# A two-layer graph convolution with residual and layer norm: the first stage's work dealt out anew over the engines, and squared differences summed on ScalarE in the second

**Trace summary.** The page is one execution under the profiler, slowest core; times in us unless marked ns, Lnnn a source line. Parts: engine busy times, 40 slices in busy tenths (PEclk is TensorE's granted clock), DMA queues, the critical chain, the costliest instruction groups (busy, mean ns, idle before and its releaser), DMA issues.

```text
span 2553.1 us, 53977 instructions
## 1 busy us (share of the span) xinstructions
PE 2411.3 (94%) x14252; PEld 2025.2 (79%) x14252; DVE 2318.2 (91%) x5410; ACT 1806.3 (71%) x3962; POOL 1742.9 (68%) x1606
## 2 busy tenths in 40 slices
PE   1699999999999999999999999789999999999997
PEld 1488888888888788888888887568888888888886
DVE  6799999999998899999999998669999999999998
ACT  0488989998988899889998987545444444444444
POOL 3476777777777677776777776547777777777775
PEclk9899999999999999999999999899999999999999
DMA  6397666555666755666555655345555555554442
GB/s 115 96 254 220 188 183 190 184 181 187 185 184 178 170 182 181 189 184 189 184 181 184 187 185 166 119 127 153 152 150 151 148 148 147 147 147 142 136 126 60
DMA packets 229635, 419.88 MB, mean 164 GB/s; under 512 B 48628, under 2 KB 153204, under 8 KB 229308
## 3 DMA queue, kind: packets, MB, share of 16 engines
q1 hardware_dynamic: 177516, 323.17, 37.2%
q0 software_dynamic: 51200, 94.10, 18.1%
q10 hardware_dynamic: 864, 2.01, 0.6%
HBM read 248.41 MB, written 181.85 MB: 169 GB/s over the span
## 4 chain that ended last, share of the span: by engine, by line
DVE 28%; issue 27%; ACT 20%; PE 20%; DMA 2%; DVEq 1%; ACTq 1%; SPq 0%; POOLq 0%; POOL 0%
DVE st_d L818 10%; PE psum L1261 7%; ACT zg L669 7%; ACT xt_hi L653 6%; PE psum L1294 4%; DVE work L979 3%; ACT ht_hi L641 3%; ACT xt L652 3%; DVE mv_d L829 2%; DVE work L985 2%; PE psum L1285 2%; PE psum L1149 2%; DVE work L966 1%; DVE zg L807 1%; DVE ht_lo L797 1%
## 5 line engine op out<-in xcount | busy, mean ns | idle before, releaser
L520 POOL TENSOR_TENSOR xt_lo<-xt,xt_hi 128x512 fp32r<-128x512 f32 x392 | 510.8, 1323 | 336.5 <-ACT xt_hi L653 336.5
L979 DVE SCALAR_TENSOR_TENSOR work<-work,psum 128x1024 f32<-128x1024 f32 x400 | 486.1, 1215 | 11.7 <-issue 10.8
L985 DVE TENSOR_REDUCE work<-work 128x256 f32<-128x1024 f32 x400 | 486.3, 1216 | 7.0
L1138 PE MATMUL psum<-root_hi,ht_lo 128*128 128x256 f32 x1568 | 437.1, 279 | 0.0
L1138 PE MATMUL psum<-root_lo,ht_hi 128*128 128x256 f32 x1568 | 437.0, 279 | 0.0
L1138 PE MATMUL psum<-root_hi,ht_hi 128*128 128x256 f32 x1568 | 436.8, 279 | 0.0
L669 ACT ACTIVATE zg<-zg,nb_d,rs_d 128x256 f32<-128x256 f32 (+1 forms) x784 | 410.1, 613 | 1.3 <-DVE nb_d L837 1.3
L1261 PE MATMUL psum<-root_sb,work 128*128 128x256 f32 x1600 | 380.5, 381 | 4.3 <-ACT work L749 4.3
L807 DVE TENSOR_TENSOR zg<-psum,xg 128x512 f32<-128x512 f32 x392 | 269.9, 689 | 93.8 <-PE psum L1138 74.2
L641 ACT ACTIVATE ht_hi<-psum 128x512 fp32r<-128x512 f32 x392 | 233.9, 597 | 136.1 <-PE psum L1122 88.4
L1261 PEld LDWEIGHTS psum<-root_sb,work 128*128 128x128 f32 x1600 | 289.7, 191 | 35.9 <-ACT work L749 4.6
(11 more groups left out here) (122 smaller groups left out, 5256.2 us busy)
## 6 DMA issues: line engine op xcount, KB each, us to landing
xg<-in_x SPq DMA_DIRECT2D x195, 512.0 KB, 5.6
out_y<-zg SPq DMA_DIRECT2D x195, 512.0 KB
src_rows<-work SPq DMA_DIRECT2D x200, 128.0 KB, 4.2
agg<-work SPq DMA_DIRECT2D x200, 128.0 KB
work<-src_rows SPq DMA_DIRECT2D x200, 128.0 KB, 2.1
work<-agg SPq DMA_DIRECT2D x200, 128.0 KB, 2.1
trow<-typ_slots SPq DMA_DIRECT2D x16, 600.0 KB, 5.4
work<-in_x,src_sb POOLq DMA_INDIRECT x200, 5.4
```

The costliest lines, as they stand in the source:

```text
L520: nc.gpsimd.tensor_tensor(xt_lo[:, b, k, 0:4 * m], xt[:, k, 0:4 * m], xt_hi[:, b, k, 0:4 * m].bitcast(F32), ALU.subtract).then_inc(xt_spli ...
L979: nc.vector.scalar_tensor_tensor(out_ap, four, scalar, w_ap, op, ALU.mult).then_inc(e.prod, 1)
L985: nc.vector.tensor_reduce(msg[:, b, :].rearrange("p (b o) -> p o b", o=4), prod[:, b, :].rearrange("p (o b i) -> p o b i", o=4, i=4), AX.X ...
L1138: last = nc.tensor.matmul(psum[0:m, ZB, a * D:(a + 1) * D], part[:, j, t * m:(t + 1) * m], root[:, j, :], start=False, stop=(a == 1 and j ...
```

**Timings so far.**

| what | value |
|---|---|
| median of 3 runs | 2556.03 us (2555.18 to 2558.66) |
| the profiled execution | 2555.01 us, span 2553.1 us |
| PE busy (matmul) | 2411.3 us, 94% |
| DVE busy | 2318.2 us, 91% |
| ACT busy | 1806.3 us, 71% |
| POOL busy | 1742.9 us, 68% |
| chain that ended last | DVE 28%, issue 27%, ACT 20%, PE 20% |

**Reference program.**

```python
def rgcn_layer(x, src, dst, edge_type, W, root, bias):
    out = x @ root + bias
    for r in range(16):
        mask = edge_type == r
        s = segment_sum(x[src] * mask[:, None], dst, N)
        cnt = segment_sum(mask, dst, N)
        h = s / maximum(cnt, 1.0)[:, None]
        out += einsum('nbi,bio->nbo', h.reshape(N, 64, 4), W[r]).reshape(N, 256)
    return out

h = relu(rgcn_layer(x, src, dst, edge_type_16, W1, root1, bias1))
y = layernorm(x + rgcn_layer(h, src, dst, edge_type_16, W2, root2, bias2))
```

**Change tried.** First stage:

- The low part of the transposed `x` is formed by VectorE straight from PSUM; GpSimd formed it from a float32 copy that ScalarE made, and that copy is gone.
- The sum of the four products of a message is formed by GpSimd in two additions; VectorE formed it in one reduction.
- The second layer's bias is written into PSUM by ScalarE (`seed_z`); TensorE added it with a matmul.
- The relu's rows (`ht_hi`, `ht_lo`) have two buffers, the rows of the output `zg` three instead of two.
- Standard deviation, reciprocal and normalisation of a group run during the next group's step, the sum of a chunk's messages too. The loop is unrolled by 12 groups, not 4, and the loads and seeds ahead of it are changed accordingly.

Second stage:

- VectorE's addition of `x` also accumulates the row's sum, a small operation turns it into minus the mean, and ScalarE sums the squares of the differences from the mean. `bn_stats` and `bn_aggr` are gone.

```diff
-A_IT = (SINGLE - A_PRO) // 4
+A_UN = 12
+A_IT = (SINGLE - A_PRO) // A_UN
...
-        ht_hi, ht_lo = (sb(s, [P, 2, G], F32R) for s in ("ht_hi", "ht_lo"))
+        ht_hi, ht_lo = (sb(s, [P, 2, 2, G], F32R) for s in ("ht_hi", "ht_lo"))
-        zg = sb("zg", [P, 2, 4, D])
-        xt = sb("xt", [P, 2, G])
+        zg = sb("zg", [P, 3, 4, D])
...
@@ gpsimd @@
-            def low_x(g, k, m=P):
-                pool.wait_ge(xt_copied, g.times(2, 1 + k))
-                nc.gpsimd.tensor_tensor(xt_lo[:, b, k, 0:4 * m], xt[:, k, 0:4 * m],
-                                        xt_hi[:, b, k, 0:4 * m].bitcast(F32), ALU.subtract).then_inc(xt_split, 1)
+            def add_halves(n):
+                four = prod[:, n.at % 2, :].rearrange("p (k i) -> p k i", i=4)
+                pool.wait_ge(ea.prod, n.at + 1)
+                nc.gpsimd.tensor_tensor(four[:, :, 0:2], four[:, :, 0:2], four[:, :, 2:4],
+                                        ALU.add).then_inc(ea.half, 1)
+            def add_pairs(n):
+                b = n.at % 2
+                four = prod[:, b, :].rearrange("p (o b i) -> p o b i", o=4, i=4)
+                pool.wait_ge(ea.half, n.at + 1)
+                if n.at >= 2:
+                    pool.wait_ge(ea.agg, n.at - 1)
+                nc.gpsimd.tensor_tensor(msg[:, b, :].rearrange("p (b o) -> p o b", o=4), four[:, :, :, 0],
+                                        four[:, :, :, 1], ALU.add).then_inc(ea.red, 1)
...
-                while slots_done < min(2 * NCH, 2 * (k + 1) if k < SINGLE else 2 * SINGLE + 4 * (k + 1 - SINGLE)):
+                while slots_done < min(2 * NCH, 2 * (k + 1) + (k + 1) // 6):
...
@@ scalar @@
-            def xt_copy(g, k, m=P):
-                nc.scalar.copy(xt[:, k, 0:4 * m], psum[:, XT[k], 0:4 * m])
+            def high_x(g, k, m=P):
                 nc.scalar.copy(xt_hi[:, b, k, 0:4 * m], psum[:, XT[k], 0:4 * m]).then_inc(xt_copied, 1)
+            def seed_z(g, q, m=P):
+                if q or g.at > 0:
+                    act.wait_ge(z_added, g.times(2, q))
+                else:
+                    act.wait_ge(opened, 3)
+                nc.scalar.copy(psum[0:m, ZB, :].rearrange("p (a d) -> p a d", a=2),
+                               b2_seed[0:m, :].unsqueeze(1).broadcast_to([m, 2, D])).then_inc(z_seeded, 1)
             def seed(g, j, m=P):
-                nc.scalar.activation(psum[:, HT[j], 0:4 * m], ones_r[:, 0:4 * m].bitcast(F32), ACT.Copy,
-                                     scale=b1_cols[:, j:j + 1]).then_inc(seeded, 1)
+                nc.scalar.copy(psum[:, HT[j], 0:4 * m],
+                               b1_cols[:, j:j + 1].broadcast_to([P, 4 * m])).then_inc(seeded, 1)
...
+            def step(g, ns, late):
+                before, g1, g2, g3 = g.plus(-1), g.plus(1), g.plus(2), g.plus(3)
+                seed(g1, 1, size(g1))
+                deviation(before, size(before))
+                seed_z(g, 1, size(g))
+                relu(g1, 0, size(g1))
+                normalise(before, 0, size(before))
+                carry_rows(late[0])
+                normalise(before, 1, size(before))
+                relu(g1, 1, size(g1))
+                seed_z(g1, 0, size(g1))
+                aggregate_copy(late[0])
+                seed(g2, 0, size(g2))
+                high_x(g3, 0, size(g3))
+                high_x(g3, 1, size(g3))
...
@@ vector @@
+            def low_x(g, k, m=P):
+                dve.wait_ge(xt_copied, g.times(2, 1 + k))
+                nc.vector.tensor_tensor(xt_lo[:, b, k, 0:4 * m], psum[:, XT[k], 0:4 * m],
+                                        xt_hi[:, b, k, 0:4 * m].bitcast(F32), ALU.subtract).then_inc(xt_split, 1)
...
+            def step(g, ns, late):
+                add_x(g, 0, size(g))
+                inverse(before, size(before))
+                statistics(g, 0, size(g))
+                scaled_mean(before, size(before))
+                low_x(g2, 0, size(g2))
+                low_x(g2, 1, size(g2))
+                low_h(g1, 0, size(g1))
+                add_x(g, 1, size(g))
+                chunk_messages(ns[0])
+                low_h(g1, 1, size(g1))
+                statistics(g, 1, size(g))
+                moments(g, size(g))
+                suffix_matrix(ea, ns[0])
...
@@ tensor @@
             def layer2(g, q, m=P):
-                nc.tensor.matmul(psum[0:m, ZB, :], ones_r[:, 0:m], b2_rows[:, :, :].rearrange("p a d -> p (a d)"),
-                                 start=True, stop=False)
+                pe.wait_ge(z_seeded, g.times(2, 1 + q))
...
@@ second stage @@
+            def p_squares(n):
+                nc.scalar.activation(squares[:, :], ze[:, q, :], ACT.Square, bias=minus_e[:, b:b + 1],
+                                     accum_out=square_e[:, b:b + 1]).then_inc(p_square, 1)
...
-                nc.vector.tensor_tensor(ze[:, q, :], psum[:, Z2[n.at % 2], 0:D], xd[:, q, :], ALU.add).then_inc(p_z, 1)
+                nc.vector.scalar_tensor_tensor(ze[:, q, :], psum[:, Z2[n.at % 2], 0:D], 1.0, xd[:, q, :], ALU.mult,
+                                               ALU.add, accum_out=total_e[:, b:b + 1]).then_inc(p_z, 1)
-                nc.vector.bn_stats(st_e[:, b, :], ze[:, q, :]).then_inc(p_st, 1)
-                nc.vector.bn_aggr(mv_e[:, b, :], st_e[:, b, :]).then_inc(p_mv, 1)
```

More of the change, by code:

```diff
@@ L171, in program @@
         slot_ix = sb("slot_ix", [P, NCH], I32)
-        st_e = sb("st_e", [P, 2, 6])
-        mv_e = sb("mv_e", [P, 2, 2])
-        sd_e, rs_e, nb_e = (sb(s, [P, 2]) for s in ("sd_e", "rs_e", "nb_e"))
+        total_e, minus_e, square_e, sd_e, rs_e, nb_e = (
+            sb(s, [P, 2]) for s in ("total_e", "minus_e", "square_e", "sd_e", "rs_e", "nb_e"))
+        squares = sb("squares", [P, D], BF16)
         work = sb("work", [P, WORK])
@@ L259, in __init__ @@
                 self.prod = sem(f"{ph}_prod")
+                self.half = sem(f"{ph}_half")
                 self.red = sem(f"{ph}_red")
@@ L268, in program @@
         p_xd, p_y_out = sems("p_xd", 8), sems("p_y_out", 8)
-        (p_tx, p_txc, p_m1, p_hadd, p_t2, p_t2c, p_m2, p_z, p_st, p_mv, p_sd, p_rs, p_nb, p_y) = (
-            sem(f"p_{s}") for s in ("tx", "txc", "m1", "hadd", "t2", "t2c", "m2", "z", "st", "mv", "sd", "rs", "nb",
+        (p_tx, p_txc, p_m1, p_hadd, p_t2, p_t2c, p_m2, p_z, p_minus, p_square, p_sd, p_rs, p_nb, p_y) = (
+            sem(f"p_{s}") for s in ("tx", "txc", "m1", "hadd", "t2", "t2c", "m2", "z", "minus", "square", "sd", "rs", "nb",
                                     "y"))
-        LD_CONST, LD_LATE = 4 * 16, 9 * 16
+        LD_CONST, LD_LATE = 6 * 16, 7 * 16
         def col(tensor, n):
@@ L333, in y_store @@
                 sp.wait_ge(y_done, g.times(1, 1))
-                sp.dma_start(group(y, g.n) if m == P else tail(y), zg[0:m, g.at % 2]).then_inc(y_out[g.at % 2], 16)
+                sp.dma_start(group(y, g.n) if m == P else tail(y), zg[0:m, g.at % 3]).then_inc(y_out[g.at % 3], 16)
             def x_load(g, m=P):
@@ L360, in step @@
                     x_load(g4, size(g4))
+                for n in late:
+                    agg_store(n)
                 if g.i is None and g.at == NG + 1 - ALONE:
-                    agg_store(Idx(NCH - 1))
                     first_loads()
@@ L456, in _ @@
             p_slots(sp, ((0, later_loads),))
-            sp.wait_ge(y_out[0], 16 * ((NG + 2) // 2))
-            sp.wait_ge(y_out[1], 16 * ((NG + 1) // 2))
+            for r in range(3):
+                sp.wait_ge(y_out[r], 16 * ((NG - r) // 3 + 1))
             for r in range(8):
@@ L623, in _ @@
                 if k == SCATTER_LAG:
-                    pool.wait_ge(y_out[0], 16 * ((NG + 2) // 2))
-                    pool.wait_ge(y_out[1], 16 * ((NG + 1) // 2))
+                    for r in range(3):
+                        pool.wait_ge(y_out[r], 16 * ((NG - r) // 3 + 1))
                 if k >= SCATTER_LAG:
@@ L664, in deviation, with normalise @@
                                      bias=eps_col[0:m, :]).then_inc(sd_done, 1)
-            def normalise(g, m=P):
+            def normalise(g, q, m=P):
                 act.wait_ge(nb_done, g.times(1, 1))
-                for t in range(4):
-                    last = nc.scalar.activation(zg[0:m, g.at % 2, t, :], zg[0:m, g.at % 2, t, :],
+                for t in (2 * q, 2 * q + 1):
+                    last = nc.scalar.activation(zg[0:m, g.at % 3, t, :], zg[0:m, g.at % 3, t, :],
                                                 ACT.Identity, bias=nb_d[0:m, t:t + 1], scale=rs_d[0:m, t:t + 1])
-                last.then_inc(y_done, 1)
+                if q:
+                    last.then_inc(y_done, 1)
             def aggregate_copy(n):
@@ L687, in carry_rows @@
                 nc.scalar.copy(msg[0:2, n.at % 2, :], source).then_inc(ea.carry, 1)
-            def step(g, ns):
-                g1, g2, g3 = g.plus(1), g.plus(2), g.plus(3)
+            def step(g, ns, late):
+                before, g1, g2, g3 = g.plus(-1), g.plus(1), g.plus(2), g.plus(3)
```

(149 more changed lines are left out.)

139 lines of the change are left out of this document (57 added, 82 removed).

**Outcome.** The kernel now needs 0.74% less time.

The changed kernel takes 2539.03 us (median of 4 runs, 2534.36 to 2539.42), the kernel before 2555.61 us beside it. The ratio is 0.9926, with a 95% interval of 0.9912 to 0.9941: faster by 0.7%, some 17 us, where 65 us had been forecast. The profiled execution spans 2536.9 us, against 2553.1 us before.

What follows compares the result with a forecast made beforehand. The prediction took TensorE and VectorE, plus small waits, to bound the first stage and nearly full TensorE the second; 55 us and 10 us off gave 2556 - 65 = 2491 us, range 2450 to 2545 us in 8 cases of 10.

Steps and rivals of the forecast that it cites:

- 55 us off the first stage: First stage: about 7.6 us a group instead of 7.88, 0.28 us less in each of 196 groups, 55 us.
- 10 us off the second: Second stage: 0.05 us a chunk, 10 us, as TensorE keeps all its work and has only 8 idle us in 700.
- startup changes by little: Start of the kernel: little change expected, no size given.
- The rival that was given for a slower kernel: First stage: VectorE idles 0.63 us beside 7.41 us of work, 8.04 us a group, kernel near 2578 us; slower given 0.09.
- the limits of TensorE and VectorE: First stage: TensorE's floor about 7.4 us a group, VectorE's work 7.41 us; with small waits about 7.6 us.
- the two bias matmuls: First stage, TensorE: two matmuls a group go, 443 ns each, about half counted for overlap, 0.45 us a group.
- 0.69 us had been taken: First stage, VectorE: each of two new differences costs like its 0.69 us additions from PSUM, 1.38 us together.
- GpSimd has room: First stage, GpSimd: two 1.295 us subtractions give way to additions estimated at 1.3 and 0.7 us, with room left.

**Why the prediction was wrong.**

**The main cause of the measured outcome.** The changed kernel's first-stage loop is unrolled by 12 groups instead of 4, and VectorE's part of it is 378 instructions. After each of its 13 jumps back VectorE stands idle for about 3 us or more; ScalarE and TensorE wait behind it, and behind 11 of the 13 TensorE runs a few us at half its clock. Packets in the instruction queue at the jumps (two within 7 us of the one looked at, none in a whole pass of a kernel that does not stall) suggest that instructions are fetched again meanwhile; which ones they carry, no view shows.

Three pairs of runs price this and leave only the length of the body. The changed kernel with 4 groups in the loop and four buffers for the output rows took 2457.0 us, with 12 groups and the same four buffers 2514.4 us: the unrolling alone costs 57 us. The changed kernel itself, with 12 groups and three buffers, took 2539.0 us, so that it lies 82 us above the kernel with 4 groups, nearly all of it in groups 15 to 183 (1349.4 us against 1268.2). The 25 us between 57 and 82 came with three buffers instead of four, in kernels that both stall; three buffers without a stall were not run, and 16 of the 25 us also went when VectorE's loop was only moved to another place in its program (2523.0 us). Last, in the kernel before, unrolled by 12, 48 tiny memsets in VectorE's body (388 instructions instead of 340) raised the time from 2549.8 to 2620.4 us, 7 us of it by work (0.04 us in each of 168 groups) and the rest by long groups after the jumps.

**The step that failed.** The prediction summed two terms, 55 us off the first stage and 10 us off the second, and "startup changes by little". The unrolling by 12 stood in the diff and was given no term at all. It was the largest one, with the other sign: +57 us for the unrolling at equal buffers, +81 us in the loop as the change was made. The rival that was given for a slower kernel, VectorE's idle 0.63 us a group staying beside longer work, did not happen either: with 4 groups in the loop, and so without the stall, VectorE is busy 489.67 of 500 us. That 2539 us lies inside the range of 2450 to 2545 us is luck: two terms that the sum did not have, the stall and the last groups below, went against each other.

**The first stage's groups.** Expected: the limits of TensorE and VectorE, 7.6 us a group instead of 7.88, that is 0.28 us less. Undisturbed groups went from 7.80 us in the mean to 7.52 us for most of those in the changed kernel, and to 7.50 us in the mean with 4 groups in the loop: 0.28 to 0.30 us. The reasons given fit the records: the two bias matmuls are gone; the low part of x costs VectorE 681 ns where 0.69 us had been taken; GpSimd has room, 305.67 of 500 us busy. No run took these parts apart. In the loop as a whole, without the stall, the gain is 52 us (1320.5 to 1268.2).

**The last groups.** No term stood for them either. Seven groups near the end of the first stage take two chunks each. Most of them took 14.2 to 15.5 us before and take 9.8 us now, which with the groups around them is 36 us less (137.3 to 101.0 for groups 183 to 195). It is what turned the loop's loss of 29 us into a kernel that is faster. GpSimd's new pace, which leaves no slot gathers for them, is not the reason: put into the kernel before alone it gave 2551.2 us against 2552.6 us, and these groups did not shorten. In the trace of the kernel before, the matmul that sums a chunk (L1160) waits for the row that ScalarE carries over from the chunk before it, and the second half of the group's own product stands behind it in TensorE's list; in the changed kernel a chunk is summed one group later, behind other work. This matmul's waits from 1580 to 1680 us (in total, times, longest), before and changed:

```profile
PE psum L1160 <- ACT work L687: 26.5, 7, 3.9
PE psum L1191 <- ACT work L692: 7.2, 7, 1.4
```

That the order is the reason was read from the traces and not tried.

**The second stage.** Expected: 0.05 us a chunk, 10 us, since TensorE keeps its work and has 8 idle us in 700. Measured: 8.8 us (860.9 to 852.1). VectorE's busy time fell from 684.21 to 653.12 us in 700, and TensorE still fills 695.00: what left VectorE was not at the limit, as forecast.

**The sum.** Before to changed, by spans: +28.9 in the loop, -36.3 in the last groups, -8.8 in the second stage, +0.1 at the start: -16.2 us together, where 65 us had been forecast. With 4 groups in the loop and so without the stall it is -97.9 us. Those 2457 us too lie within 2450 to 2545, but 34 us below the 2491 us that were named; the last groups, for which there was no term, give 36 us, about as much.

Open: where between 340 instructions, which do not stall, and 378, which do, the limit lies, and what sets it; why the last groups are shorter; and why the stalling kernels differ among each other (2539.0 us, 2523.0 us with VectorE's loop moved, 2514.4 us with a fourth output buffer).

**What to carry to other kernels.**

A diff that changes how often a loop is unrolled has a term of its own: count the instructions of the longest bodies on each engine, register and semaphore instructions with them, and compare with bodies that the trace shows to return without a gap. Here an engine close to the limit stalled at the return, the others waited with it, and TensorE mostly paid again by its clock. In a profile it shows as idle time released by "issue" at the first operation of the body, at even distances, with packets in the instruction queue; a mean over a long stretch hides it, the time from group to group shows it at once.

**What the runs showed of the hardware.**

- VectorE jumped back over bodies of 116, 130, 254 and 340 instructions without a stall (0.24 to 0.27 us from the jump to the next instruction where the body was 340), and stalled at each of its 13 returns at 378 and 388, wherever the body stood in its program (three places for 378 and 388, two for 340). VectorE's idle time there is 2.5 to 4.6 us at most returns and 5 to 9 us at some others.
- The Trainium skill, "Runtime: NRT & Kernel Launch", section "Instruction fetch mechanics", gives an engine other than TensorE room for 512 instructions, in two blocks of 256. The gap after a jump and the fetches agree with the page. Its size and its borders do not, and the measurement decides: bodies of 378 and 388 instructions are shorter than 512 and stall, and if the two blocks are those that the body lies in, the body at 607 to 947 would fit and the one at 727 to 1067 would not, and neither stalls; a body of 378 at 825 to 1203 would fit, and it stalls. The fetches here are packets of 8 KB, where the page has blocks of 16 KiB.
- The fetches are packets of 8 KB in the instruction queue: 72, 73, 73 and 66 from 300 to 1500 us in the four kernels that stall, 7 to 9 in the others.
- TensorE's body, in the trace 600 matmuls, 600 weight loads and 117 of its sequencer's instructions, and ScalarE's of 303 instructions returned without a stall in the kernel before unrolled by 12.
- TensorE idle for 2.91 us was followed, about 0.6 us after it had begun again, by a stretch at 1.2 GHz (granted clock 0.83 in the mean over 10 us), in which matmuls of 256 columns started 0.21 us apart instead of 0.12 us.
